# Low rank activation blocks: swapped by ScalarE and added by VectorE in place of a product with a selecting matrix

**Profiler page.** How to read it: one execution, slowest core, us unless ns; L and a number is a source line. 1 busy time by engine, 2 the same in 40 slices (tenths; PEclk the granted TensorE clock), 3 DMA queues, 4 the chain that set the end, 5 groups by cost and what they waited for, 6 DMA issues and landing times.

```text
span 387.4 us, 5839 instructions
## 1 busy us (share of the span) xinstructions
PE 376.4 (97%) x2250; PEld 310.5 (80%) x2250; DVE 255.1 (66%) x406; ACT 168.6 (44%) x306; POOL 82.3 (21%) x68
## 2 busy tenths in 40 slices
PE   8999999899999999999999999999999999999894
PEld 4877887799888879998888799988887899996341
DVE  2659999826476665273766652738889632797994
ACT  6536798202355563023555630225576500254122
POOL 2101434311133223111232231112322412000000
PEclk9699999999999999999999999999999999999999
DMA  6897564197220000222200002254000499983235
GB/s 195 284 278 255 170 247 157 56 340 148 40 43 0 0 2 1 43 40 40 42 0 3 1 0 42 42 85 104 2 0 1 135 293 228 160 208 66 83 136 218
DMA packets 81964, 40.53 MB, mean 105 GB/s; under 512 B 52344, under 2 KB 72840, under 8 KB 81808
## 3 DMA queue, kind: packets, MB, share of 16 engines
q1 hardware_dynamic: 69280, 37.80, 36.5%
q10 hardware_dynamic: 12480, 1.56, 2.7%
q0 software_dynamic: 176, 0.79, 0.5%
HBM read 26.38 MB, written 13.75 MB: 104 GB/s over the span
## 4 chain that ended last, share of the span: by engine, by line
PE 91%; DVE 6%; issue 1%; DVEq 0%; ACT 0%
PE ps L610 42%; PE ps L599 20%; PE ps L620 5%; PE ps L546 4%; PE ps L641 4%; PE ps L778 3%; PE ps L506 2%; PE ps L758 2%; PE ps L675 2%; PE ps L643 2%; PE ps L555 1%; DVE y_buf L1116 1%; DVE down_w L1035 1%; DVE s L1115 1%; PE ps L562 1%
## 5 line engine op out<-in xcount | busy, mean ns | idle before, releaser
L977 POOL TENSOR_TENSOR h_lo<-a_buf,h_hi 128x512 fp32r<-128x512 f32 (+1 forms) x44 | 58.0, 1319 | 125.2 <-ACT h_hi L878 125.2
L599 PE MATMUL ps<-down_w,h_hi 128*128 128x288 f32 (+1 forms) x352 | 77.0, 300 | 0.9 <-DVE down_w L1035 0.9
L599 PE MATMUL ps<-down_w,h_lo 128*128 128x288 f32 (+1 forms) x352 | 74.9, 294 | 0.0
L610 PE MATMUL ps<-x_hi,gate_w 128*128 128x512 f32 (+1 forms) x176 | 69.9, 397 | 0.0
L610 PE MATMUL ps<-x_hi,up_w 128*128 128x512 f32 (+1 forms) x176 | 69.7, 396 | 0.2 <-DVE b_buf L1235 0.2
L610 PE MATMUL ps<-x_lo,gate_w 128*128 128x512 f32 (+1 forms) x176 | 69.4, 395 | 0.0
L610 PE MATMUL ps<-x_lo,up_w 128*128 128x512 f32 (+1 forms) x176 | 69.3, 394 | 0.0
L599 PEld LDWEIGHTS ps<-down_w,h_hi 128*128 128x128 f32 (+1 forms) x352 | 57.3, 189 | 2.7 <-POOL h_lo L977 1.2
L599 PEld LDWEIGHTS ps<-down_w,h_lo 128*128 128x128 f32 (+1 forms) x352 | 56.3, 188 | 0.0
L1243 DVE TENSOR_TENSOR a_buf<-a_buf,b_buf 128x512 f32<-128x512 f32 (+1 forms) x44 | 50.0, 1136 | 9.0 <-ACT a_buf L919 7.9
L1235 DVE TENSOR_TENSOR b_buf<-ps,b_buf 128x512 f32<-128x512 f32 (+1 forms) x44 | 30.2, 687 | 18.9 <-ACT b_buf L908 14.7
(11 more groups left out here) (177 smaller groups left out, 464.2 us busy)
## 6 DMA issues: line engine op xcount, KB each, us to landing
x_nat<-in_x SPq DMA_DIRECT2D x4, 1024.0 KB, 7.6
out<-x_nat SPq DMA_DIRECT2D x16, 256.0 KB, 2.2
turned<-x_nat SPq DMA_DIRECT2D x12, 256.0 KB, 3.3
x_nat<-in_down_q SPq DMA_DIRECT2D x11, 256.0 KB, 3.1
x_nat<-in_gate_q SPq DMA_DIRECT2D x10, 256.0 KB, 6.4
x_nat<-in_up_q SPq DMA_DIRECT2D x10, 256.0 KB, 8.4
edges<-zeros SPq DMA_DIRECT2D x4, 512.0 KB, 8.5
xt<-turned SPq DMA_DIRECT2D x6, 256.0 KB, 3.7
```

The costliest lines, as they stand in the source:

```text
L599: last = mm(ps[:, 4 + 2 * (j % 2) + m, 0:HALF + R], part[0:k, ic, j * P:(j + 1) * P], down_w[0:k, ic, m, :], start=first, stop=end)
L610: last = mm(ps[0:k, bank(ic, 2 * m), :], w[:, H * ic + c * k:H * ic + (c + 1) * k], part[:, c, :], start=c == 0 and part is x1_hi, stop=c ...
L977: nc.gpsimd.tensor_tensor(h_lo[0:k, ic, :], a_buf[0:k, ic % 2, :], plain(h_hi[0:k, ic, :]), ALU.subtract).then_inc(h_lo_ready, 1)
```

**Timings so far.**

| what | value |
|---|---|
| time, median of 3 runs | 388.02 us (387.72 to 388.36) |
| the profiled execution's own time | 389.16 us |
| its span in the trace | 387.4 us |
| PE busy | 376.4 us (97% of the span) |
| DVE busy | 255.1 us (66%) |
| ACT busy | 168.6 us (44%) |
| chain that ended last, by engine | PE 91%, DVE 6%, issue 1% |

**Task.**

```python
def _qlinear(x, q, scale, A, Bm):          # R = 32, LR_SCALE = 0.02
    w = (q.astype(jnp.float32) - Q_ZERO) * (scale * Q_STEP)[:, None]
    y = jnp.einsum('bsh,oh->bso', x, w)
    return y + LR_SCALE * (x @ A @ Bm)
g = _qlinear(x, gate_q, gate_scale, gate_A, gate_B)
u = _qlinear(x, up_q, up_scale, up_A, up_B)
h = jax.nn.silu(g) * u
return _qlinear(h, down_q, down_scale, down_A, down_B)
```

**Patch.** The product with `sel` is left out, with the load of `sel`. ScalarE copies the four blocks of 32 rows to `p_swap`, with the two blocks of each side exchanged; VectorE adds the unexchanged result to it, so that both blocks of a side hold the sum; ScalarE writes the high part of the sum to one pair of blocks of `t4` and VectorE the low part to the other. `p_swap` and `p_sum` lie in the second buffers of `a_buf` and `b_buf`. ScalarE's copy to `t4` now comes ahead of its copy of the up product of chunk 0, and VectorE does the last step of the previous tile (`down_sum`) between the two low parts.

```diff
-        pa = [h_hi[:, IC - 2, :], h_lo[:, IC - 2, :]]
+        p_swap, p_sum = a_buf[:, 1, :], b_buf[:, 1, :]
+        def part_rows(p, m, v):
+            return p[(2 * m + v) * R:(2 * m + v + 1) * R]
...
-            sp.dma_start(stage_sel[:], sel_in).then_inc(sel_w_in, 16)
...
-                pe.wait_ge(p_hi_ready, 2 * (t + 1))
-                pe.wait_ge(p_lo_ready, 2 * (t + 1))
-                for m in range(2):
-                    mm(ps[:, sel_bank(t, m), :], sel[:], pa[m], start=True, stop=True).then_inc(sel_mm, 1)
...
-            def x_a_high(t):
+            def swap_parts(t):
                 act.wait_ge(p_mm, t + 1)
-                for m, rows in enumerate(high_rows):
-                    activation(pa[m][rows], ps[rows, bank(0, 1), :], copy, scale=LR_SCALE).then_inc(p_hi_ready, 1)
+                for m in range(2):
+                    for v in range(2):
+                        last = activation(part_rows(p_swap, m, v), part_rows(ps[:, bank(0, 1), :], m, 1 - v), copy,
+                                          scale=LR_SCALE)
+                    last.then_inc(p_swapped, 1)
...
             def repeated_high(t):
-                for m in range(2):
-                    act.wait_ge(sel_mm, 2 * t + m + 1)
-                    activation(t4[m], ps[:, sel_bank(t, m), :], copy).then_inc(t4_hi_ready, 1)
+                for m, rows in enumerate(high_rows):
+                    act.wait_ge(p_sum_ready, 2 * t + m + 1)
+                    activation(t4[m][rows], p_sum[rows], copy).then_inc(t4_hi_ready, 1)
...
                     activation(a_buf[0:k, ic % 2, :], ps[0:k, bank(ic, 0), :], copy,
                                scale=gate_sc[0:k, ic:ic + 1]).then_inc(ag_ready, 1)
+                    if ic == 0:
+                        repeated_high(t)
                     act.wait_ge(q_mm, 2 * n + 2)
+                    if ic == 1:
+                        act.wait_ge(t4_lo_ready, 2 * t + 2)
                     activation(b_buf[0:k, ic % 2, :], ps[0:k, bank(ic, 2), :], copy,
                                scale=up_sc[0:k, ic:ic + 1]).then_inc(au_ready, 1)
-                    if ic == 0:
-                        repeated_high(t)
...
-            def x_a_low(t):
-                for m in range(2):
-                    dve.wait_ge(p_hi_ready, 2 * t + m + 1)
-                    v.scalar_tensor_tensor(pa[m][low_rows[m]], ps[high_rows[m], bank(0, 1), :], LR_SCALE,
-                                           plain(pa[m][high_rows[m]]), ALU.mult, ALU.subtract).then_inc(p_lo_ready, 1)
+            def add_parts(t):
+                for m, rows in enumerate(high_rows):
+                    dve.wait_ge(p_swapped, 2 * t + m + 1)
+                    v.scalar_tensor_tensor(p_sum[rows], ps[rows, bank(0, 1), :], LR_SCALE, p_swap[rows], ALU.mult,
+                                           ALU.add).then_inc(p_sum_ready, 1)
...
                 if t > 0:
-                    x_a_low(t)
+                    add_parts(t)
                     down_low(t - 1, TG - 1)
-                    down_sum(t - 1, TG - 1)
-                for m in range(2):
+                for m, rows in enumerate(high_rows):
                     dve.wait_ge(t4_hi_ready, 2 * t + m + 1)
-                    v.tensor_tensor(t4[m][64:P], ps[64:P, sel_bank(t, m), :], plain(t4[m][64:P]),
+                    v.tensor_tensor(t4[m][low_rows[m]], p_sum[rows], plain(t4[m][rows]),
                                     ALU.subtract).then_inc(t4_lo_ready, 1)
+                    if t > 0 and m == 0:
+                        down_sum(t - 1, TG - 1)
```

More of the change, by code:

```diff
@@ L72, in build @@
           lr_a, lr_b, down_q, down_s, down_a, down_b, conv_w, ctx_w, fside, ffn_w,
-          batch_mask, ident_in, sel_in, turned, edges, ffn_turned, bias_row, lr_b_rows, out):
+          batch_mask, ident_in, turned, edges, ffn_turned, bias_row, lr_b_rows, out):
     with ExitStack() as ctx:
@@ L109, in build @@
         b_buf = sb("b_buf", [P, 2, TILE], F32)
-        sel = sb("sel", [P, P], F32R)
         gate_sc = sb("gate_sc", [P, IC], F32)
@@ L139, in build @@
         stage_lr_a = sb("stage_lr_a", [P, HC, 2, R], F32, early)
-        stage_sel = sb("stage_sel", [P, P], F32, early)
         stage_mask = sb("stage_mask", [P, GROUPS + P], F32, early)
@@ L143, in build @@
         stage_ctx_w = sb("stage_ctx_w", [P, S], F32, early)
-        used = 4 * (COND_COLS + 2 * B + 3 * EXPERTS + B + 6 + S + S // OB * P + 3 * TILE + P + HC * 2 * R + P
+        used = 4 * (COND_COLS + 2 * B + 3 * EXPERTS + B + 6 + S + S // OB * P + 3 * TILE + P + HC * 2 * R
                     + GROUPS + P + S + S)
@@ L200, in build @@
         mixw_in = sem("mixw_in")
-        sel_w_in = sem("sel_w_in")
         x_in = [sem(f"x_in{t}") for t in range(TILES)]
@@ L242, in build @@
         x1_hi_ready, x1_lo_ready = sem("x1_hi_ready"), sem("x1_lo_ready")
-        p_mm, p_hi_ready, p_lo_ready = sem("p_mm"), sem("p_hi_ready"), sem("p_lo_ready")
-        sel_mm, t4_hi_ready, t4_lo_ready = sem("sel_mm"), sem("t4_hi_ready"), sem("t4_lo_ready")
+        p_mm, p_swapped, p_sum_ready = sem("p_mm"), sem("p_swapped"), sem("p_sum_ready")
+        t4_hi_ready, t4_lo_ready = sem("t4_hi_ready"), sem("t4_lo_ready")
         q_mm, l_mm = sem("q_mm"), sem("l_mm")
@@ L307, in bank @@
             return 4 * (ic % 2) + n
-        def sel_bank(t, m):
-            return bank(1 if t == 0 else 0, 2 * m + 1)
         split_buf = [a_buf[:, 1, :], b_buf[:, 1, :], a_buf[:, 0, :], b_buf[:, 0, :]]
-        pa = [h_hi[:, IC - 2, :], h_lo[:, IC - 2, :]]
+        p_swap, p_sum = a_buf[:, 1, :], b_buf[:, 1, :]
         high_rows, low_rows = (slice(0, 64), slice(64, P)), (slice(64, P), slice(0, 64))
@@ L836, in _ @@
             split_mixed(0)
-            act.wait_ge(sel_w_in, 16)
-            activation(sel[:], stage_sel[:], copy)
-            x_a_high(0)
+            swap_parts(0)
             def spread_rest(q):
@@ L894, in _ @@
                 if t > 0:
-                    x_a_high(t)
+                    swap_parts(t)
                     down_high(t - 1, TG - 1)
@@ L1073, in _ @@
             v.tensor_scalar(up_sc[:], up_sc[:], Q_STEP, None, ALU.mult).then_inc(scale_ready, 1)
-            x_a_low(0)
+            add_parts(0)
             dve.wait_ge(ctx_in, 3 * 16)
@@ L1394 @@
                                  batch // GB % TG == np.arange(P) // PLACES], axis=1).astype(np.float32)
-    sel = (np.arange(P)[:, None] % R == np.arange(P)[None, :] % R).astype(np.float32)
     arrays = {
@@ L1408 @@
         "ffn_w": a(L1_ffn_weight)[t_order][:, order].reshape(HC, P, H).transpose(1, 0, 2).reshape(P, -1),
-        "batch_mask": batch_mask, "ident": np.eye(P, dtype=np.float32), "sel": sel,
+        "batch_mask": batch_mask, "ident": np.eye(P, dtype=np.float32),
     }
```

**Predicted.** The prediction took TensorE as the limit, busy for 97% of the span. Three tiles at 0.47 us give 1.4 us, with perhaps 0.1 us of tile 0: 386.6 us, 8 times in 10 between 386.1 and 387.3.

**Effect.** Run time stayed within half a per cent, down by 0.31%.

The changed kernel takes 386.84 us (median of 21 runs), the kernel before 388.18 us (21 runs beside it). The ratio is 0.9969, with a 95% interval of 0.9957 to 0.9981: faster by 0.3%.

The account below looks back on a forecast made before the run.

Parts of the forecast that it names:

- The price of a product: Tiles 1 to 3: products with sel cost the distance between starts, not their duration; 0.47 us for each tile.
- Tile 0 gives nothing: Tile 0: VectorE's low part and the first B product stay, TensorE waits longer; perhaps 0.1 us gained.
- The added work fits: ScalarE and VectorE, tile 1: four copies delay them by 1.2 us; t4d's low part ends near 104.7 us, in time.
- The spare time: Tile 1: TensorE wants t4d's low part near 105.0 us, about 3.7 us after the copies begin; 0.3 us to spare.
- the slower outcome that the prediction named: Tiles 1 to 3: copies or sums 0.3 us longer stall TensorE about 1 us each, near 389.6 us; slower 0.04.
- The rest moves forward: After tile 3: everything hangs on TensorE's end of the down projection and moves forward with it.

**Why the prediction was right.**

It gave 386.6 us, between 386.1 and 387.3, and faster with a chance of 0.76. The time is 386.84 us, 1.34 below the 388.18 us beside it.

**Main cause.** In three of the four tiles of tokens, tiles 1 to 3, TensorE's products follow each other without a gap, and leaving out the two products with `sel` ends each tile earlier by the distance between their starts, 0.46 us for the two. With two products of the same shape put back in these tiles, and the rest of the change kept, the kernel took 388.13 us, the kernel before 388.38 us beside it, and each of the three stages that hold these products was that of before to 0.02 us.

**The price of a product.** The prediction took the distance between two starts (0.23 us), not the duration (0.39 us). By the durations three tiles would have given 2.4 us. The traces show 0.43 to 0.46 us for each tile. The Trainium skill (TensorE: Matmul & The Clock Gate, section Back-to-back issue gap) gives about 131 ns for each product of 512 columns in a sustained stream of weight loads and products, and 216 ns for an isolated one at the full clock. The rows of this kernel, at a granted clock of 1.00, show 232 ns for each pair of weight load and product (16 of them in 3.72 us). Neither figure is met, and the measurement decides.

**Tile 0 gives nothing.** The claim was that in tile 0 VectorE's low part of `t4`, behind its context work, sets the first small B product, and that TensorE would only wait longer. The idle time there grew from 0.30 to 0.71 us, and the tile gained 0.06 us. Two products put back in tile 0 alone moved nothing: 76.11 us from the small product to tile 1 with and without them. The reason was told too narrowly. With VectorE's context work of tile 0 moved behind the first low part, the kernel took 386.79 us: TensorE was 0.57 us earlier and lost most of it within 2.5 us to the next sum on VectorE, which works there without a break; 0.13 us was left at the end of the tile.

**The added work fits.** ScalarE's four copies were to take about 2.4 us. The low part of `t4d`, which VectorE makes behind its second sum and which a product of the previous tile's down projection needs, was to end 3.5 us behind the copies' start. The copies took 2.40, and the low part ended 3.34 us behind (103.60 - 100.26). That a copy which shifts 32 rows, or a sum that reads both memories, might be slower did not come true: 589 ns and 690 ns, against 593 and 684 to 693 ns of the forms they replace.

**The spare time was mis-sized.** The prediction had 0.3 us to spare. It counted to the product with t4d, about 3.7 us behind the copies' start (104.00 - 100.26), but t4d is the stationary side, and its weight load stands one product ahead, 3.51 us behind (103.77 - 100.26). That the low part came 0.1 us sooner than expected made up for part of the error. With one further copy of 0.61 us on ScalarE in each of tiles 1 to 3, these tiles lost 0.39, 0.41 and 0.41 us, so the margin is 0.2 us. It did not change the outcome, but the slower outcome that the prediction named was nearer than it said: that one copy took nearly the whole gain (388.14 us against 388.38 us of the kernel before). The kernel before had far more to spare, 1.63 us in tile 1, as its weight load shows, against the end of the low part at 103.60 us:

```profile
105.23 0.19 PEld L562 LDWEIGHTS ps<-down_b,t4d 128*128 128x128 f32 x1
```

The new chain took 0.98 us of it (the low part ends 3.34 in place of 2.36 us behind the copies' start), and the products left out took 0.48, since TensorE wants the result that much sooner (3.51 in place of 3.99 us).

**The rest moves forward.** From the first convolution product to the end the two kernels take 57.46 and 57.38 us, so what TensorE gained in the tiles reached the end.

**What to carry to other kernels.**

Price a product in a saturated TensorE stream by the distance between starts, and only in the stages where the stream has no gap; where it has one, the saving goes into the gap, as in tile 0. Before moving work to other engines, count their new chain up to the weight load of the product that needs it, if the result is the stationary side: here the result came 1.0 us later, was wanted 0.5 us sooner, and of 1.6 us 0.2 us remained. The second term is easily left out: a product that goes makes its successors' operands due sooner. An order that gets one result out earlier on an engine that is full gives it back at the next result; here 0.13 us of 0.57 stayed at the end of the tile.

**What the runs showed of the hardware.**

The granted clock in the opening differs from run to run, and sorts the times. Busy time and clock from 10 to 18 us (the column after POOL is the granted clock), of the kernel before:

```profile
10.00:18.00 8.00, 8.00 (x38) 6.42 (x38) 4.57 (x15) 4.05 (x13) 1.64 (x1) 0.57 0.88 287
```

of the changed kernel:

```profile
10.00:18.00 8.00, 7.56 (x45) 6.46 (x45) 5.42 (x16) 4.47 (x13) 1.64 (x1) 0.79 0.83 256
```

and of that with the products back in tile 0:

```profile
10.00:18.00 8.00, 7.55 (x53) 6.15 (x53) 6.79 (x19) 5.23 (x15) 1.64 (x1) 1.00 0.75 244
```

The full clock is the level of 2.4 GHz; below 1 the level of 1.2 GHz was granted for part of the stretch, with TensorE busy all the while or nearly (8.00, 7.56 and 7.55 of 8 us). In the kernel before it had been busy without a break, at 1.00, in the 2 us ahead of this stretch. The small product A starts at 24.88, 23.95 and 22.47 us. All kernels have three groups of times: before near 386.8, 388.2 and 389.4 us, with mean granted clocks of about 0.996, 0.993 and 0.989 over the run, changed near 385.4, 386.8 and 387.9, with about 0.998, 0.995 and 0.991. Group against group the change is worth about 1.4 us, as in the traces, though one run of either kernel can stand 2.7 us from another.

ScalarE's copies from SBUF took 621 to 631 ns for 64x512, those from PSUM 589 to 593. The Trainium skill (VectorE: DVE Perf Modes, section The TRN2 errata) has a copy from SBUF dearer by a fixed 52 cycles at 1.2 GHz, an estimate of 43 ns from its table; the 28 to 42 ns here come near it, a little below. VectorE's low parts took 685 to 689 ns with both inputs in SBUF and 686 to 695 ns with one in PSUM, so there the place made no difference of more than 9 ns.
